# Local normalisation moved ahead of a barrier, a denser first prototype stage and grouped causal mask products in a two-layer attention kernel on eight cores

## What was changed

It has four parts.

- The tensors that `Local` needs first are allocated outside the memory that it takes over, and the first sequence's normalisation, its transposes, its copy and its windows run ahead of the barrier (`vector_first`, `pool_first`, `scalar_first`, `tensor_first`), with the first 11 ticks of the expert stage of the second sequence (its statistics and normalised rows). The margins are cleared at the program's start, and the sum of M over its heads is done in steps 28 and 29 of `Latent`.
- The first prototype stage has 54 ticks, not 64, and the side plan for that part of `Latent` is laid over 100 slots, not 126.
- That stage takes main banks 0 to 2 for its second to fourth down product, and turns in two banks in alternation; it waits for the last exponential of `Latent` for that.
- In the scores of `Latent` the causal mask is added first, by one product for a score bank, not by one for each head behind its score.

```diff
+class ProtoFirst:
+    WEIGH_AT, DOWN_AT, TURN_AT, BACK_AT, UP_AT, ADD_AT = (43, 44, 45, 46), (36, 40, 41, 42), (44, 45, 47, 49), (45, 46, 48, 50), (46, 48, 50, 51), 53
+    TICKS = 54
...
 class Proto:
-    TICKS = 64
+    TICKS, ADD_AT = 64, 63
...
     def down_bank(self, use, k):
+        if use == 0 and k:
+            return self.m.main[k - 1]
         return self.m.main[k] if use == self.LAST else self.m.side[0]
...
     def turn_bank(self, use, k):
+        if use == 0 and k % 2:
+            return self.m.main[0]
         return self.m.main[NT + k % 2] if use == self.LAST else self.m.side[1]
...
         def down(use, k):
-            if k and use != self.LAST:
+            if use == 0 and k:
+                pe.wait_ge(*m.scores_read)
+            elif k and use != self.LAST:
                 pe.wait_ge(self.hw_done.sem, self.hw_done.at(use, k))
...
-                pe.wait_ge(self.hw_done.sem, self.hw_done.at(use))
+                pe.wait_ge(self.hw_done.sem, self.hw_done.at(use, 1 if use == 0 else NT))
...
 class Latent
-    SIDE = (81, 95, 126)
+    SIDE = (81, 95, 100)
+    SUM_M = ((28, 1), (29, 1))
...
+            nc.tensor.matmul(bank[:, :, qb * P:(qb + 1) * P], m.identb[:, :], bc(m.causal[:, :], 1, j1 - j0), start=True, stop=False,
+                             skip_group_check=True)
             for j in range(j0, j1):
-                nc.tensor.matmul(bank[:, j - j0, :], self.qS[:, (b * NG + g) % 2, j, qb * P:(qb + 1) * P], self.latS[:, b, 0:(qb + 1) * P],
-                                 start=True, stop=False, skip_group_check=True)
-                last = nc.tensor.matmul(bank[:, j - j0, qb * P:(qb + 1) * P], m.identb[:, :], m.causal[:, :], start=False, stop=True,
-                                        skip_group_check=True)
+                last = nc.tensor.matmul(bank[:, j - j0, :], self.qS[:, (b * NG + g) % 2, j, qb * P:(qb + 1) * P], self.latS[:, b, 0:(qb + 1) * P],
+                                        start=False, stop=(j == j1 - 1), skip_group_check=True)
...
 class Local
+    def vector_clear(self):
+        nc = self.nc
+        nc.vector.memset(self.xnT[:, :, 0:QW - 1], 0.0).then_inc(self.cleared.sem, 1)
+        nc.vector.memset(self.xnT[:, :, QW - 1 + L:], 0.0).then_inc(self.cleared.sem, 1)
+        nc.vector.memset(self.x_first[:, :, :], 0.0).then_inc(self.cleared.sem, 1)
+        nc.vector.memset(self.x_const[:, :, 0:1], 0.0).then_inc(self.cleared.sem, 1)
...
+    def vector_first(self, dve, side):
+        m, norm = self.m, self.norm
+        side.start(m.before_local, len(m.before_local))
+        dve.wait_ge(m.proto.done.sem, m.proto.done.at(0))
+        norm.vector_stats(dve, 0, 0)
+        side.tick(5)
+        norm.vector_apply(dve, 0, 0)
+        side.finish()
+        self.windows(dve, 0)
+
+    def pool_first(self, pool, side):
+        side.start(self.m.before_local, len(self.m.before_local))
+        self.norm.pool_rstd(pool, 0)
+        side.finish()
+
+    def scalar_first(self, act, side):
+        side.start(self.m.before_local, len(self.m.before_local))
+        self.copy_norm(act, 0)
+        side.finish()
+
+    def tensor_first(self, pe, side):
+        side.start(self.m.before_local, len(self.m.before_local))
+        self.norm.tensor(pe, 0, self.bank(("norm", 0, 0)))
+        side.finish()
...
     def vector(self, dve, side):
-        dve.wait_ge(m.proto.done.sem, m.proto.done.at(0))
-        norm.vector_stats(dve, 0, 0)
-        nc.vector.memset(self.xnT[:, :, :], 0.0).then_inc(self.cleared.sem, 1)
-        norm.vector_apply(dve, 0, 0)
-        nc.vector.memset(self.x_first[:, :, :], 0.0).then_inc(self.cleared.sem, 1)
-        nc.vector.memset(self.x_const[:, :, 0:1], 0.0).then_inc(self.cleared.sem, 1)
         nc.vector.memset(self.zT[:, :, 0:1], 0.0).then_inc(self.cleared.sem, 1)
         nc.vector.memset(self.qk[:, :, :, 1, 0:QW], 0.0).then_inc(self.cleared.sem, 1)
-        dve.wait_ge(*m.m1_ready)
-        sum_M(0)
-        windows(0)
-        sum_M(1)
...
-            beside_latent1 = ticks("moe", moe, 2, 0) + ticks("proto", proto, 0, 0)
-            beside_local0 = ticks("moe", moe, 3, 1) + ticks("proto", proto, 1, 1)
+            beside_latent1 = ticks("moe", moe, 2, 0) + ticks("proto", proto, 0, 0, 0, ProtoFirst.TICKS)
+            m.before_local = ticks("moe", moe, 3, 1, 0, 11)
+            m.scores_read = (latent.exp.sem, latent.exp.at(latent.UNITS - 1))
+            beside_local0 = ticks("moe", moe, 3, 1, 11) + ticks("proto", proto, 1, 1)
```

More of the change, by code:

```diff
@@ L487, in down_bank @@
     def down_bank(self, use, k):
+        if use == 0 and k:
+            return self.m.main[k - 1]
         return self.m.main[k] if use == self.LAST else self.m.side[0]
     def on(self, use):
-        return ProtoLast if use == self.LAST else self
+        return ProtoLast if use == self.LAST else ProtoFirst if use == 0 else self
     def norm_bank(self, use):
@@ L600, in tick @@
                 weigh(use, self.on(use).WEIGH_AT.index(t))
-            elif t == 63 and use < self.LAST - 1:
+            elif use < self.LAST - 1 and t == self.on(use).ADD_AT:
                 add(use, b)
@@ L668, in turn @@
             pe.wait_ge(self.hw_done.sem, self.hw_done.at(use, k + 1))
-            free = k - 1 if use == self.LAST else k
+            free = k - 1 if use in (0, self.LAST) else k
             if free > 0:
@@ L879, in vector @@
     def vector(self, dve, side):
+        self.m.local.vector_clear()
         side.finish()
@@ L1439, in vector @@
                     norm.vector_apply(dve, 1, 1)
+                if (s, slot) in self.SUM_M:
+                    m.local.vector_sum_M(dve, self.SUM_M.index((s, slot)))
                 side.tick()
@@ L1742, in __init__, with allocate_first @@
                 self.jobs += self.projections(self.PE_PROJECT, step, slot)
-    def allocate(self, sb):
+    def allocate_first(self, sb):
         self.norm = Norm(self.nc, sb, self.m, "local")
@@ L1747, in allocate @@
         self.kwin = sb("kwin", [P, NB, NW, self.KEYS])
+        self.x_first = sb("local_x_first", [P, NB, P])
+        self.x_const = sb("local_x_const", [P, NB, 1 + P])
+        self.M_sum = sb("local_M_sum", [P, D])
+        self.psS, self.psJ = self.m.main[0:2], self.m.main[2:6]
+    def allocate(self, sb):
         self.xwin = sb("xwin", [P, NB, self.NPAIR, D])
@@ L1752, in allocate @@
         self.zT = sb("local_zT", [P, H, 1 + L])
-        self.x_first = sb("local_x_first", [P, NB, P])
-        self.x_const = sb("local_x_const", [P, NB, 1 + P])
-        self.M_sum = sb("local_M_sum", [P, D])
         self.nmax = sb("local_nmax", [P, 4, NG])
@@ L1758, in allocate @@
         self.rinv = sb("local_rinv", [P, 4, NG])
-        self.psS, self.psJ = self.m.main[0:2], self.m.main[2:6]
     def pairs(self, kind, v):
@@ L1867, in add_bias @@
             nc.gpsimd.tensor_tensor(xb, xb, bc(m.b_out[:, :], 1, NT), ALU.add).then_inc(self.biased.sem, 1)
-        self.norm.pool_rstd(pool, 0)
         add_bias(0)
@@ L1885, in pool, with windows @@
         side.finish()
+    def windows(self, dve, b):
+        dve.wait_ge(self.norm.out.sem, self.norm.out.at(b))
+        xnT, kwin = self.xnT[:, b], self.kwin[:, b]
+        for i in (1, 0):
+            self.nc.vector.tensor_scalar(kwin[:, :, i * QW:(i + 1) * QW], xnT[:, i * QW:i * QW + L].rearrange("p (w k) -> p w k", k=QW),
+                                         xnT[:, QW - 1:QW], None, ALU.subtract).then_inc(self.keys.sem, 1)
+    def vector_clear(self):
[4 more added lines that the diff above has]
+        nc.vector.memset(self.x_const[:, :, 0:1], 0.0).then_inc(self.cleared.sem, 1)
@@ new lines, in vector_sum_M @@
+    def vector_sum_M(self, dve, half):
+        dve.wait_ge(*self.m.m1_ready)
+        at = slice(half * D // 2, (half + 1) * D // 2)
+        self.nc.vector.tensor_reduce(self.M_sum[:, at], self.m.M1[:, :, at].rearrange("p h o -> p o h"), AX.X, ALU.add).then_inc(self.summed.sem, 1)
+    def vector_first(self, dve, side):
[7 more added lines that the diff above has]
+        self.windows(dve, 0)
@@ L1887, in vector, with copy_norm @@
+    def copy_norm(self, act, b):
+        nc, norm = self.nc, self.norm
+        norm.scalar(act, b, self.bank(("norm", b, 0)), self.xnT_of(b))
+        act.wait_ge(norm.out.sem, norm.out.at(b))
+        act.wait_ge(self.cleared.sem, 4)
+        nc.scalar.copy(self.x_const[:, b, 1:1 + P], self.xnT[:, b, QW - 1:QW].broadcast_to([P, P]))
+        nc.scalar.copy(self.x_first[:, b, 0:1], self.xnT[:, b, QW - 1:QW]).then_inc(self.first.sem, 1)
     def vector(self, dve, side):
         nc, m, norm = self.nc, self.m, self.norm
[L1890 to L1896, removed]
@@ L1933, in add @@
                     m.proto.norm.vector_partials(m.proto.LAST, b, (k - 1,))
-        def sum_M(half):
-            at = slice(half * D // 2, (half + 1) * D // 2)
-            nc.vector.tensor_reduce(self.M_sum[:, at], m.M1[:, :, at].rearrange("p h o -> p o h"), AX.X, ALU.add).then_inc(self.summed.sem, 1)
```

(29 more changed lines are left out.)

## The program it belongs to

```python
x = x + 0.5 * ffn0(layernorm(x))      # softmax gate over 8 experts, gates under 0.1 dropped
x = x + attn0(layernorm(x))           # causal attention, 16 heads, keys and values from a 32-wide latent
x = x + 0.5 * ffn0(layernorm(x))
x = x + 0.5 * ffn1(layernorm(x))      # the two nearest of 32 prototypes, each a rank 16 map:
    # d2 = x2 + p2 - 2 x P^T; w = softmax(-sqrt(d2)); top 2, renormalised
    # h = B[idx] x ; y = A[idx] h + bias[idx] ; out += w * y
x = x + attn1(layernorm(x))           # windows of 16 tokens, neighbours and first token, heads mixed by w_th
x = x + 0.5 * ffn1(layernorm(x))
```

## Where the time went without the edit

| | |
|---|---|
| median of 3 runs | 434.93 us (434.34 to 435.11) |
| the profiled execution, its own time | 435.42 us |
| span of the slowest core (core 0) | 433.8 us |
| spans of the eight cores | 426.9 to 433.8 us |
| TensorE busy | 372.7 us, 86% |
| ScalarE / VectorE / GpSimd busy | 243.8 / 222.8 / 160.3 us |

### One profiled run, no edit

The page is one execution under the profiler, slowest core; times in us unless marked ns, Lnnn a source line. Parts: engine busy times, 40 slices in busy tenths (PEclk is TensorE's granted clock), DMA queues, the critical chain, the costliest instruction groups (busy, mean ns, idle before and its releaser), DMA issues. The chain is left out here.

```text
span 433.8 us, 11296 instructions; the slowest of 8 cores (426.9 to 433.8 us)
## 1 busy us (share of the span) xinstructions
PE 372.7 (86%) x3621; PEld 276.6 (64%) x3621; DVE 222.8 (51%) x682; ACT 243.8 (56%) x877; POOL 160.3 (37%) x224
## 2 busy tenths in 40 slices
PE   4998899889969997999687487969879999989986
PEld 4574556578646766746464465548468877867765
DVE  2363475745654576466873484465243244354353
ACT  1245678868676786487732134654236575767222
POOL 5360147865444466268550111432021111232020
PEclk9987679999999997799999879995989999999999
DMA  5760221221541552210000000000000000000000
GB/s 147 150 188 16 69 64 45 56 64 38 145 147 33 175 137 51 51 48 3 0 2 2 0 0 2 3 2 2 0 2 3 2 2 2 5 2 2 3 24 26
DMA packets 21305, 18.54 MB, mean 43 GB/s; under 512 B 7808, under 2 KB 16320, under 8 KB 20992
## 3 DMA queue, kind: packets, MB, share of 16 engines
q1 hardware_dynamic: 18368, 13.63, 12.6%
q10 hardware_dynamic: 2880, 4.19, 3.2%
HBM read 7.32 MB, written 2.62 MB: 23 GB/s over the span
## 5 line engine op out<-in xcount | busy, mean ns | idle before, releaser
L1526 POOL TENSOR_TENSOR latent_p<-latent_p,latent_rinv 128x512 f32<-128x512 f32 (+1 forms) x96 | 83.6, 899 | 79.9 <-DVE latent_rinv L1387 79.9
L1468 ACT ACTIVATE latent_p<-bank,latent_nmax 128x128 f32<-128x128 f32 (+3 forms) x128 | 67.4, 539 | 16.1 <-DVE latent_nmax L1382 15.6
L1382 DVE TENSOR_REDUCE latent_nmax<-bank 128x1 f32<-128x384 f32 (+3 forms) x88 | 54.5, 636 | 21.8 <-PE bank L1615 21.7
L1613 PE MATMUL bank<-latent_stack,q_stack 128*128 128x128 f32 (+3 forms) x128 | 52.2, 460 | 13.4 <-ACT latent_p L1468 8.5
L1862 POOL TENSOR_TENSOR local_p<-local_p,local_rinv 128x256 f32<-128x256 f32 x32 | 19.8, 619 | 84.7 <-DVE local_rinv L1910 83.9
L1625 PE MATMUL bank<-ident,latent_p 128*128 128x128 f32 x320 | 45.2, 284 | 4.9 <-POOL latent_p L1526 3.0
L2010 ACT ACTIVATE local_p<-bank,local_nmax 128x65 f32<-128x65 f32 x128 | 38.6, 325 | 11.9 <-DVE local_nmax L1905 11.9
L1476 ACT COPY latent_pT<-bank 128x512 f32<-128x512 f32 x56 | 32.3, 593 | 20.8 <-PE bank L1625 20.4
L1625 PEld LDWEIGHTS bank<-ident,latent_p 128*128 128x128 f32 x320 | 36.8, 148 | 7.9 <-issue 7.4
L1613 PEld LDWEIGHTS bank<-latent_stack,q_stack 128*128 128x128 f32 x128 | 26.5, 210 | 23.3 <-issue 22.9
L388 PE MATMUL bank<-expert_w,moe_xnT 128*128 128x512 f32 x64 | 36.0, 671 | 2.0 <-ACT moe_wT L346 1.1
(11 more groups left out here) (241 smaller groups left out, 745.3 us busy)
## 6 DMA issues: line engine op xcount, KB each, us to landing
q_stack<-q_high SPq DMA_DIRECT2D x56, 64.0 KB, 2.0
q_stack<-q_low SPq DMA_DIRECT2D x56, 64.0 KB, 2.0
Wqk<-in_L_attn_w_qkv SPq DMA_DIRECT2D x2, 512.0 KB
products_per_g<-fold_buf ACTq DMA_DIRECT2D x1, 1024.0 KB, 5.3
rows_per_h<-products_per_g ACTq DMA_DIRECT2D x1, 1024.0 KB, 7.3
products_per_h<-fold_buf ACTq DMA_DIRECT2D x1, 1024.0 KB, 4.7
x_res<-in_L_attn_x_bld SPq DMA_DIRECT2D x2, 256.0 KB, 3.7
expert_w<-in_L_ffn_expert_w SPq DMA_DIRECT2D x1, 512.0 KB, 8.4
```

Of the source, the lines that this page charges most:

```text
L1382: nc.vector.tensor_reduce(self.nmax[:, u % 2, j0:j1], self.scored(u, beat), AX.X, ALU.max, negate=True).then_inc(self.mx.sem, 1)
L1468: nc.scalar.activation(self.p[:, u % self.PBUFS, j, 0:n], self.scored(u, beat)[:, j - j0, :], ACT.Exp, bias=self.nmax[:, u % 2, j:j + 1], ...
L1526: last = nc.gpsimd.tensor_tensor(pu, pu, bc(self.rinv[:, u % 4, j:j + 2], 2, end - start), ALU.mult)
L1613: nc.tensor.matmul(bank[:, j - j0, :], self.qS[:, (b * NG + g) % 2, j, qb * P:(qb + 1) * P], self.latS[:, b, 0:(qb + 1) * P], start=True, ...
```

## Forecast, written ahead of the run

Around the barrier a chain, not an engine's work, was taken as the bound. Minus 8 at the first projection, about 1 each for transposes wait, expert chain and masks, plus 1 each for sum of M and denser plan: minus 9, 426.5 us (420.5 to 431.5).

## Measured

Slower: a run takes 2.2% more time than it did.

| | before | after |
|---|---|---|
| median time | 435.02 us (434.34 to 435.19, 4 runs) | 445.02 us (442.75 to 472.11, 4 runs) |
| ratio | | 1.0215 (95%: 1.0172 to 1.0259) |
| profiled execution, its own time | 435.42 us | 442.75 us |
| spans of the eight cores | 426.9 to 433.8 us | 436.9 to 441.1 us |
| TensorE / VectorE / ScalarE / GpSimd busy | 372.7 / 222.8 / 243.8 / 160.3 us | 372.2 / 223.0 / 243.3 / 160.6 us |

The kernel is slower by 2.15%.

What follows compares the result with a forecast made beforehand.

Steps and rivals of the forecast that it cites:

- the denser plan: Latent's side plan, 119 ticks in 100 slots instead of 129 in 126: its denser ticks were to cost about 1 us.
- the expert ticks: Expert stage, second sequence: the 1.02 us wait for the expert transposes goes, and the chain, 11 ticks ahead, gives another 1.
- My main term: Prototype stage beside Latent: 119 ticks in 100 slots bring its weights some 14 slots earlier, about 6 us.
- VectorE's turn at the local statistics: Behind Latent's last addition: the local statistics start near 234 us, not 244.03, 10 us earlier.
- the forecast 8 us of gain around the barrier: Around the barrier: with the longer chain, the first projection comes near 242.5 us instead of 250.38, minus 8.
- The ladder from weights to addition: Prototype stage: four down products in four banks shrink the 13.9 us from weights to addition to about 8.
- The chain across the barrier: From prototype addition to first projection: 8.5 us instead of 7.1, with windows, second sequence's statistics and barrier in it.
- The masks: Latent's scores: forty of 128 mask products go, at 241 ns each but pipelined, leaving perhaps 1 us of gain.
- The sum of M: In Latent: doing the sum of M there costs about 1 us.
- The other side that I named: Latent's in-order queues wait on prototype ticks, addition near 241 us, longer chain outweighs the gain: 436 us; slower 0.07.

## Review

### Why the prediction was wrong

I had forecast 426.5 us, a gain of 8.5; measured was 445.02, a loss of 10.0 (ratio 1.0215; the runs that are compared have a median of 444.45). The main cause is that the change moved side ticks to other slots of the main stage, in two places, and each engine works in program order, so a tick that has to wait there stops the main stage too: the moved expert ticks cost 5.2 us in Local, and the denser plan 4.4 us in Latent.

**First place, Local, 5.2 us.** Running 11 expert ticks ahead of the barrier shortened the plan beside Local from 129 to 118 ticks over the same 86 slots, so every later tick fell on another slot. In Local's third step the prototype's cross product then stood directly behind its transposes, and TensorE stood 2.88 us for ScalarE's copy; the step took 16.3 us, not 13.0. With these ticks put back behind the barrier the kernel took 439.25 us instead of 444.45. With them left ahead, but 11 empty ticks in their place, so that the rest kept its slots, the third step took 12.5 us and the median span of the cores fell from 439.2 to 434.7 us. Normalisation and expert ticks ahead, alone on the kernel before, gave 441.79 us, a loss of 6.4. I had counted the expert ticks as a gain of 2 us, 1 for a wait of the expert transposes that goes (it did go) and 1 for a chain that is 11 ticks ahead: wrong sign.

**Second place, Latent, 4.4 us.** My main term was that 119 ticks over 100 slots bring the prototype weights 14 slots, about 6 us, earlier. That took a slot for a fixed length of time. In the trace the weights came 2.4 us later (225.2 to 227.6 us, medians of the cores), since the slots themselves grew: on one core a prototype tick waited 2.50 us on VectorE for the expert stage, the copy behind it came late, and TensorE stood for 3.34 us; just before, it had stood 2.19 us for GpSimd's scaling of the softmax rows. Between 195 and 232 us TensorE's granted clock was at the half level for 13.7 us (median), where it had been at full. Latent's last score ended 8.2 us later. I had allowed 1 us for the denser plan. With only masks, prototype stage and this plan, the kernel took 438.89 us; with the same over 116 slots, which is the old spacing, 434.53 us and a last score 9.0 us earlier. These two kernels have the same products, and TensorE was 3.1 us longer busy and 1.9 us longer idle in the dense one (means), with 7.3 us more at half clock. So about three fifths of this cost are products that took longer and the rest is waits. That the waits brought the clock down is read from their order in the trace; no run held the clock up through the same waits.

**VectorE's turn at the local statistics.** I had them near 234 us, right behind Latent's last addition, which I left at 232.8. But the dense plan finished the prototype stage before Latent's last units, whose products then stood behind it in TensorE's queue: they ran at 241.20 and the last addition at 244.37, and the statistics started at 244.58, 2.5 us after the prototype addition's end (242.07). Over 116 slots Latent's last product still ended ahead of the prototype addition (228.9 against 234.9, medians), over 100 slots behind it (240.8 against 237.9). With the late weights and the long ladder this turned the forecast 8 us of gain around the barrier into a loss of 6.6 us at the first projection (246.2 to 252.8, medians).

**The ladder from weights to addition** was to shrink from 13.9 to about 8 us. It measured 13.4 (228.66 to 242.07 on one core); over 116 slots it was about 11. The banks do help, by less than I said, and not at all under the dense plan. Over 116 slots the first projection came 3.0 us earlier than with the masks alone, and the span stayed the same. About half of that was lost to the clock (between 238 and 258 us 0.66, not 0.83, one core of each), and 1.3 us to a wait for the windows, which in that kernel stand behind both sums of M on VectorE. So what the banks are worth with the old order is not shown.

**The chain across the barrier** I had at 8.5 us from prototype addition to first projection, against 7.1 before. With normalisation and expert ticks ahead, alone on the kernel before, it was 9.5. The direction was right, the size 1 us too small. By itself, with the expert ticks behind, moving the normalisation cost 0.6 us, within noise.

**The masks** I had at a gain of 1 us, and alone on the kernel before they gave 2.1 (433.42 us, ratio 0.9962, 95% 0.9938 to 0.9986): right, and undersized. **The sum of M** in Latent I had at a cost of 1 us. Putting it back gave 2.8 us in the full change and nothing with the normalisation behind the barrier, where the put-back sums made TensorE wait 1.3 us for the windows; so its price stays open between 0 and 3 us.

**The other side that I named**, dense ticks that hold Latent's queues so that the addition still comes near 241 us, is what happened (it started at 241.38 on one core). I gave it 436 us and 7%. It missed the trapped last units of Latent and the shift of ticks in Local.

In a row, each put on top of the one before: masks -2.1, the new prototype stage at the old spacing +1.1 (with the 1.3 us wait for the windows in it), the denser spacing +4.4, the early sum of M -0.2 (with that wait gone), normalisation +0.6, expert ticks +5.2. They are differences of successive kernels, so their sum, 9.0 us, has to give the whole and proves nothing. Each is good to about 1 us.

### What to carry to other kernels

Where side work is dealt out in ticks over the slots of a main stage, a slot is no unit of time: taking ticks out of a plan or packing them denser moves every later tick onto other instructions, and what counts is what stands between a producer and its waiting consumer in each queue. In this kernel 11 ticks taken out of a plan of 129 cost 5.2 us, and the spacing of another plan 4.4. So when ticks are moved away, put empty ones in their place first, measure, and tune the spacing apart from it. And before forecasting that work ends earlier, ask what the other stage's last instructions will stand behind in the same queue.

### What the runs showed of the hardware

A few microseconds of waiting changed how long later work took. On one core of the changed kernel TensorE stood from 198.06 to 200.25 us, its granted clock fell from the full to the half level at 200.48, and the next two groups of eight 128x128 transposes took 1.73 and 1.76 us, where eight had taken 1.04 us at full clock in the kernel before. The clock was full again at 203.90, TensorE stood from 204.18 to 207.53, and at 207.31 it fell again. In the same steps of the kernel before the longest waits on that core were 1.06 and 1.65 us, and the clock stayed full. The Trainium skill, "TensorE: Matmul & The Clock Gate", section "HAM oscillation — how this bites in real kernels", says that waits inside a loop can throttle the engine again so that the next piece starts at half rate, there for waits on DMAs; the traces agree for waits on other engines, with 13.7 us at half clock between 195 and 232 us (median of the cores) where there had been none.

I had not expected that 3 us won ahead of a nearly idle stretch could vanish altogether. With the new prototype stage at the old spacing the first projection started at 242.6 us, not 245.6 as with the masks alone, and Local's first mask product came at 256.5 and 256.3 us. The half-clock time between 240 and 275 us was 10.6 us, not 6.8. Of the loss, TensorE's longer busy time from first projection to first mask product makes 1.5 us; the other 1.3 us are no matter of the clock but the wait for the windows behind both sums of M.
